# Router scores of a mixture-of-experts layer: ScalarE's sigmoid in place of exponential, clamped add and reciprocal

## The chip, the cores and the metric

The kernel runs on one NeuronCore of a Trainium2 chip, in one launch. The metric is the device time of one execution in microseconds (us), the median of three. Durations of single instructions are given in ns or us as the profile gives them. Engines: PE is TensorE (matmul), PEld its weight loads, DVE is VectorE, ACT is ScalarE, POOL is GpSimd, SP is SyncE, which here only issues DMAs.

## The reference, cut to what matters

The layer is an attention block followed by a mixture of experts, each behind a layer norm and a residual. There are T = 2048 tokens of width 128, 64 experts in 8 groups of 8, and 8 experts taken for each token.

```python
def _route(x, gate_w, gate_bias):
    T = x.shape[0]
    logits = x @ gate_w.T
    scores = jax.nn.sigmoid(logits)
    scores_for_choice = scores + gate_bias[None, :]
    grp = scores_for_choice.reshape(T, NG, E // NG)
    group_scores = jnp.sum(jax.lax.top_k(grp, 2)[0], axis=-1)
    _, gidx = jax.lax.top_k(group_scores, TOPK_GROUP)
    gmask = jnp.zeros((T, NG), dtype=scores.dtype).at[jnp.arange(T)[:, None], gidx].set(1.0)
    emask = jnp.repeat(gmask, E // NG, axis=1)
    masked = jnp.where(emask > 0, scores_for_choice, 0.0)
    _, topk_idx = jax.lax.top_k(masked, TOP_K)
    topk_w = jnp.take_along_axis(scores, topk_idx, axis=1)
    topk_w = topk_w / (jnp.sum(topk_w, axis=-1, keepdims=True) + 1e-20)
    topk_w = topk_w * ROUTED_SCALE
    ...

x = x + attention(_layernorm(x))
x = x + ffn(_layernorm(x))      # routed experts by rw, plus a shared expert
```

The attention is a complex-valued one: queries and keys of 8 heads are normalised, "entangled" in three steps, and for each token the 8 heads attend to each other (a "pattern" of 8x8 magnitudes, a softmax over it for four circuits, magnitudes clipped to 1e-6..1).

## The kernel before, in words

The 2048 tokens are four chunks of 512, and a chunk is four tiles of 128 tokens, one token per partition. The order of the work on each engine is written out by hand; semaphores join the engines, and an engine runs its own list strictly in order.

**Front part, up to about 280 us.** A software pipeline over chunks: in one stage, chunk f is projected, encoded and entangled, chunk b = f-1 goes through pattern and softmax, and chunk w = f-2 is weighed, mixed, put through the output projection, normalised a second time and routed. After the four stages an epilogue finishes the last two chunks. Keys, queries and values go through DRAM to be laid out anew; SP issues these loads in order, and `kbd` is the tile that holds the keys as TensorE's pattern products (L1753) read them.

**Routing of a chunk** is split over the engines. TensorE computes the logits (L1841) from the transposed second norm (L1696 transposes, ScalarE copies at L1515). ScalarE computes `el = exp(-logits)` into the tile `lg` (`sigmoid`, L1584). VectorE's `scores` (L1155) clamps this to 3e38, adds 1 (L1159), takes the exact reciprocal (L1160), and adds the gate bias (L1161). `groups` (L1164, 18 small operations) finds the groups taken, `experts_picked` (L1198) the eight experts and their weights; it reads the score tile once more at L1213. Then `places` turns the picks into slot rows, and GpSimd scatters the normalised tokens to these rows in DRAM, 32 indirect DMAs for each chunk (L99).

The four routing blocks stand at different places in VectorE's list, always with the score of a chunk first:

1. Chunk 0: `scores(0)` closes the stage of f = 2; behind it, in the stage of f = 3, come the clamps and signs of magnitudes 0 and 1 (`amplitudes`, L1142 and L1143), the projection (L1050), and only after the encoding `groups` and `experts_picked(0)`.
2. Chunk 1: `scores(1)` closes the stage of f = 3, and `groups`, `experts_picked(1)` and the clamps of chunk 2 follow at once. TensorE's pattern products of chunk 3 wait for the first of these clamps, since it frees their PSUM bank.
3. Chunk 2: `scores(2)`, then the clamps of magnitudes 0 and 1 of chunk 3, then `groups` and the rest.
4. Chunk 3: `hidden(0)`, `scores(3)`, `hidden(1)`, `groups`, ...: the routing stands between the first tile steps.

ScalarE's list has, around each score, the magnitudes of another chunk (`magnitudes`, L1578) and a table load wherever the next function's table isn't the one that is loaded. The compiler puts these loads in.

**Tile steps, from about 278 us.** The 16384 routed rows (8 for each token) and their padding are 128 slot tiles, taken four at a time in 64 steps. A step loads its slot rows (SP, L383, the first when the scatters of the first half have landed), transposes them (L627), multiplies by gate and up weights (L646), applies silu (ScalarE, L447) and the product (VectorE, `hidden`, L512), transposes back (L657), multiplies by the down weights (L666) and stores the rows (SP, L387). GpSimd gathers them back for each token (L427, 128 indirect DMAs, a ring of 32 rows), in an order in which the rows of late steps come late; VectorE adds them, weighted, to the residual (L543). The shared expert runs behind the last step, and the stores of the output end the program.

The lines that set the order where the change is:

```python
pe.wait_ge(amp_ready, b * 4 - 3)           # pattern(b, 0): the first clamp of chunk b-1
scores(w)                                  # last in a VectorE stage
groups(); experts_picked(NCHUNK - 3)       # ahead of amplitudes(NCHUNK - 2, k), k = 0..3
hidden(0, 0); scores(NCHUNK - 1); hidden(1, 1); groups(); hidden(2, 0); experts_picked(NCHUNK - 1)
pool.wait_ge(groups_stored, awaited[k])    # GpSimd's gather, each fourth
```

Of the kernel before, what the change touches and what calls it, by code (L numbers as in the profile page):

```python
# [11 lines left out]
ALU = mybir.AluOpType  # L12
ACT = mybir.ActivationFunctionType
# [3 lines left out]
P = 128  # L17
# [4 lines left out]
S = CHUNK // P  # L22
# [4 lines left out]
NE, NI, NG, TOPG, TOPK = 64, 88, 8, 4, 8  # L27
# [8 lines left out]
ROUND = 1.5 * 2.0 ** 23  # L36
PI_SAFE = 3.1415925
TAKEN = -3.0e38
EXP_MAX = 3.0e38


HALVES = 2
# [47 lines left out]
def has_before(n):  # L90

    return not (isinstance(n, int) and n == 0)
# [49 lines left out]
def attention(nc, x_rows, wqkv_d, bqkv_d, wout_d, bout_d, qw_d, phase_d, gates_d, logit_d,  # L142
              gw_d, gbias_d, v_d, k_d, q_d, y_d, wpack_d, slots_d, out_rows, wall, w_loaded, x, xn2, rw,
              pos, pos8, rows8, tile_col, groups_due, slots_filled, ident, bank):
    with ExitStack() as ctx:
        def sb(name, shape, dt=F32):
            return ctx.enter_context(nc.sbuf_tensor(name, shape, dt))

        def sem(name):
            return ctx.enter_context(nc.semaphore(name))  # L150
# [4 lines left out]
        def front(*shape):  # L155
# [5 lines left out]
            if len(shape) == 1:  # L161
# [106 lines left out]
        at_hi = sb("at_hi", [P, S * 8], U32)  # L268
        at_lo = sb("at_lo", [P, S * 8], U32)
        lg = sb("lg", [P, S, NE])  # L270
        el = lg
        taken_by = lg[:, 0:2, :].rearrange("p s e -> p (s e)")
        score = sb("score", [P, S, NE])
        choice = sb("choice", [P, S, NG, NE // NG])
# [6 lines left out]
        gm = sb("gm", [P, S, NG])  # L281
        masked = sb("masked", [P, S, NE])
        best = sb("best", [P, S, 8])
        rest = e1 = sb("rest", [P, S, NE])
        picked = masked
        wsum = sb("wsum", [P, S])
        wr = sb("wr", [P, S])
# [26 lines left out]
             "pat_ps", "psq_ready", "pt_ready", "ptT_ps", "mb_ready", "mbT_ps", "dm_ready", "ex_ready", "z_sum",  # L314
             "rz_ready", "rz_ps", "pr_ready", "am_ready", "r_ps", "amp_ready", "mix_ps", "mix_ready",
             "y_ps", "x1_ready"))
        (var2, std2, xn2_ready, xn2T_ps, xn2T_ready, lg_ps, el_ready) = (sem(n) for n in (
             "var2", "std2", "xn2_ready", "xn2T_ps", "xn2T_ready", "lg_ps", "el_ready"))
        last8_ps = sem("last8_ps")
        count_ps = sem("count_ps")  # L320
        (tri_ready, sel_ready, count_ready, place_ps, place_ready, rows_ready, tile_e_ready, tile_row_ps,
# [413 lines left out]
        def places_bank(m):  # L735
            return 7 if m == 0 else 5
# [4 lines left out]
        def logits_bank(r):  # L741
            return 5 if r == NCHUNK - 2 else 1
# [121 lines left out]
        def _(pool):  # L864
            c = Chain(pool, pool_s)
            g = nc.gpsimd
# [41 lines left out]
                                   base=0, pattern=[[1, NG], [-1, NG]], channel_multiplier=0))  # L908
            c.link(g.memset(eps[:, 0:1], LN_EPS))
            c.link(g.memset(eps[:, 1:2], 1e-12))  # L910
            g.memset(score[:, :, :], 0.0)
            g.memset(choice[:, :, :, :], 0.0).then_inc(consts, 1)
            for s in range(S):
                for h in range(0, HEADS, HEADS // 2):
# [90 lines left out]
        def _(dve):  # L1005
            v = nc.vector
            c = Chain(dve, dve_s)
# [147 lines left out]
            def scores(r):  # L1155
                if not has_before(r):
                    dve.wait_ge(gw_in, 16 * 2)
                dve.wait_ge(el_ready, r + 1)
                c.link(v.tensor_scalar(e1[:, :, :], el[:, :, :], EXP_MAX, 1.0, ALU.min, ALU.add))  # L1159
                c.link(v.reciprocal(score[:, :, :], e1[:, :, :]))  # L1160
                c.link(v.tensor_tensor(choice[:, :, :, :].rearrange("p s g k -> p s (g k)"), score[:, :, :],  # L1161
                                       gbias[:, :].unsqueeze(1).to_broadcast([P, S, NE]), ALU.add))

# [34 lines left out]
            def experts_picked(w):  # L1198

                carry()  # L1200
                for s in range(S):
                    k = c.step(v.max(best[:, s, :], masked[:, s, :]))
                c.after(k)
                carry()
                for s in range(S):
                    k = c.step(v.match_replace(out=rest[:, s, :], in_to_replace=best[:, s, :],
                                               in_values=masked[:, s, :], imm_value=TAKEN))
                c.after(k)
                if w >= 2:
                    dve.wait_ge(place_ps, w - 1)  # L1210
                v.tensor_scalar(sel[:, w % 2 * S:(w % 2 + 1) * S, :], rest[:, :, :], TAKEN / 2, None, ALU.is_lt)\
                    .then_inc(sel_ready, 1)
                c.link(v.scalar_tensor_tensor(out=picked[:, :, :], in0=rest[:, :, :], scalar=TAKEN / 2,  # L1213
                                              in1=score[:, :, :], op0=ALU.is_lt, op1=ALU.mult))
                c.link(v.tensor_reduce(wsum[:, :], picked[:, :, :], AX.X, ALU.add))
                c.link(v.tensor_scalar(wsum[:, :], wsum[:, :], 1e-20, None, ALU.add))
                c.link(v.reciprocal(wr[:, :], wsum[:, :]))
                c.link(v.scalar_tensor_tensor(out=rw[:, w * S:(w + 1) * S, :], in0=picked[:, :, :], scalar=2.5,
                                              in1=wr[:, :].unsqueeze(2).to_broadcast([P, S, NE]), op0=ALU.mult,
                                              op1=ALU.mult))  # L1220
# [284 lines left out]
        def _(act):  # L1505
            a_ = nc.scalar
# [76 lines left out]

            def sigmoid(r):  # L1584
                act.wait_ge(lg_ps, r + 1)
                a_.activation(el[:, :, :].rearrange("p s e -> p (s e)"), bank[logits_bank(r)][:, 0:S * NE], ACT.Exp,
                              scale=-1.0).then_inc(el_ready, 1)

            def stages(f, b=None, w=None):
                if w is not None:  # L1590
# [85 lines left out]
        def _(pe):  # L1676
# [122 lines left out]
            def weigh(b, r):  # L1799

                if r == 0:
                    pe.wait_ge(v_loaded, b * 256 + 256)
                    pe.wait_ge(am_ready, b + 1)
                    pe.nop(nofuse=True)
                elif isinstance(b, int) and b > 0:
                    pe.wait_ge(el_ready, b)
                for n in range(16):
                    for h in range(2):
                        q, slot, n1, bk = n // 4, n % 4, 16 * r + n, QUARTERS[2 * r + h][1]
                        out = bank[bk][32 * q:32 * q + 32, :].rearrange("p (d e t) -> p e t d", d=D, e=4)  # L1810
                        ins = t.matmul(out[:, slot], am[64 * h:64 * h + 64, n1, :, :].rearrange("p c i -> p (c i)"),  # L1811
                                       vbd[64 * h:64 * h + 64, n1, :, :], start=True, stop=True)
                ins.then_inc(r_ps, 1)
# [31 lines left out]
            def places(m):  # L1845

                bk = bank[places_bank(m)]
                if m == 0:
                    pe.wait_ge(tri_ready, 1)
                    pe.wait_ge(mix_ready, 2)  # L1850
                elif m == 1:
                    pe.wait_ge(state_ready["k"], NCHUNK * 6)
                else:
                    pe.wait_ge(el_ready, m)
                pe.wait_ge(sel_ready, m + 1)
                mine = sel[:, m % 2 * S:(m % 2 + 1) * S, :]
                for i in range(S):
                    ins = t.matmul(bank[counts_bank(m)][:, 0:NE], ones_r[:, :], mine[:, i, :], start=i == 0,
                                   stop=i == S - 1)
                ins.then_inc(count_ps, 1)  # L1860
                t.matmul(bk[:, 0:S * NE], upper_r[:, :], mine.rearrange("p i e -> p (i e)"), start=True, stop=False)
                for i in range(S - 1):
                    ins = t.matmul(bk[:, (i + 1) * NE:S * NE].rearrange("p (i e) -> p i e", e=NE), ones_r[:, :],
                                   mine[:, i:i + 1, :].to_broadcast([P, S - 1 - i, NE]), start=False, stop=i == S - 2)
                ins.then_inc(place_ps, 1)
# [149 lines left out]
```

## Time and profile before

| what | value |
|---|---|
| times of three runs | 530.83, 531.34, 531.69 us; median 531.34 |
| span of the profiled execution (the page gives no other time for it) | 531.3 us |
| TensorE | 430.2 us busy, 81% of the span |
| VectorE | 364.2 us, 69% |
| ScalarE | 270.4 us, 51% |
| GpSimd | 304.3 us, 57% |
| chain that ended last | TensorE 55%, VectorE 23%, DMA 9%, ScalarE 7% |

The span reaches from the first to the last instruction of one execution. The chain that ended last is followed back from the last instruction, at each step to what released it. A busy share is an average over parts with different limits: TensorE's 81% comes mostly from the tile steps. What an operation off the chain is worth has to be read at its own place: what ends last there, and who waits.

### The profile page before, as it was taken

To read this page: it belongs to the slowest core of one execution; us is meant where nothing else is said; L and a number is where in the kernel's file an instruction comes from. 1 tells how busy PE (TensorE), PEld (TensorE's weight loads), DVE (VectorE), ACT (ScalarE), POOL (GpSimd) and SP (SyncE) were. 2 spreads that over 40 slices of the span, in tenths; PEclk is the share of its full clock that TensorE was granted. 3 is DMA by queue.
4 is the path that set the end of the run, shared out by engine and by line. 5 is a ranking of instruction groups with operands and counts; after the bars stand their busy time and mean duration, and the time that the engine had idled before them with its cause. 6 is when DMAs were issued, how large, how long until landed. Compare 5 with 4: busy or idle time off the path is not lost.

```text
span 531.3 us, 12132 instructions
## 1 busy us (share of the span) xinstructions
PE 430.2 (81%) x3688; PEld 350.7 (66%) x3689; DVE 364.2 (69%) x1008; ACT 270.4 (51%) x483; POOL 304.3 (57%) x364
## 2 busy tenths in 40 slices
PE   5494898999988894947438689999999999999930
PEld 2242845874676354837137679999999999997520
DVE  5887255686689898964954935888666666666742
ACT  5882466458635662024115457777656566663200
POOL 8830220023120077777777777877777775777774
PEclk9699589859975898667657989999999999999975
DMA  8239939858892149489582546767777776754142
GB/s 199 48 129 221 257 123 295 109 177 309 229 273 15 41 127 231 88 224 332 170 257 83 156 149 221 232 209 236 217 227 230 226 229 211 228 174 153 43 113 55
DMA packets 107996, 96.20 MB, mean 181 GB/s; under 512 B 34482, under 2 KB 82866, under 8 KB 107954
## 3 DMA queue, kind: packets, MB, share of 16 engines
q1 hardware_dynamic: 94290, 61.95, 43.7%
q0 software_dynamic: 12800, 33.57, 19.2%
q8 instruction: 23, 0.38, 0.3%
q10 hardware_dynamic: 864, 0.14, 0.2%
q14 instruction: 19, 0.16, 0.1%
HBM read 44.25 MB, written 51.38 MB: 180 GB/s over the span
## 4 chain that ended last, share of the span: by engine, by line
PE 55%; DVE 23%; DMA 9%; ACT 7%; issue 4%; SPq 1%; POOL 1%; POOLq 0%; DVEq 0%
PE bank L646 14%; PE bank L666 10%; PE bank L627 5%; PE bank L657 5%; PE bank L1753 4%; DMA yin<-y_rows 2%; PE bank L1733 2%; DMA vbd<-slot_rows,rows 2%; PE bank L1811 2%; DMA y_rows<-mix 1%; PE bank L1821 1%; DVE x L543 1%; DMA kbd<-k_strips 1%; DVE wall L1105 1%; PE bank L1795 1%
## 5 line engine op out<-in xcount | busy, mean ns | idle before, releaser
L99 POOL DMA_INDIRECT slot_rows<-xn,rows x128 | 130.9, 1023 | 70.1 <-issue 38.1
L427 POOL DMA_INDIRECT vbd<-slot_rows,rows x128 | 127.7, 997 | 43.9 <-issue 30.8
L646 PE MATMUL bank<-wall,amp 128*128 x512 | 90.9, 322 | 7.1 <-DVE sh_hid L512 4.3
L646 PEld LDWEIGHTS bank<-wall,amp 128*128 128x128 f32 x512 | 79.5, 196 | 8.5 <-issue 8.3
L924 POOL DMA_DIRECT2D slot_rows<-pos x32 | 17.4, 561 | 91.2 <-ACT wall L1530 56.9
L512 DVE TENSOR_TENSOR sh_hid<-ex,bank 128x176 f32<-128x176 f32 x128 | 42.5, 336 | 37.6 <-ACT ex L447 30.8
L666 PE MATMUL bank<-wall,amp 88*128 x512 | 67.7, 275 | 0.5 <-DVE qs L518 0.5
L666 PEld LDWEIGHTS bank<-wall,amp 88*128 88x128 f32 x512 | 62.4, 192 | 1.3 <-issue 1.2
L438 ACT ACTIVATE amp<-bank 128x512 f32<-128x512 f32 x64 | 38.1, 596 | 32.8 <-PE bank L627 32.8
L447 ACT ACTIVATE ex<-bank 128x176 f32<-128x176 f32 x128 | 40.5, 317 | 24.0 <-PE bank L646 22.8
L1753 PEld LDWEIGHTS bank<-qs,kbd 128*32 128x32 f32 x1024 | 47.0, 208 | 8.4 <-DMA kbd<-k_strips 5.4
L1753 PE MATMUL bank<-qs,kbd 128*32 128x16 f32 x1024 | 47.4, 249 | 5.6 <-DMA kbd<-k_strips 4.5
L543 DVE SCALAR_TENSOR_TENSOR x<-vbd,wk,x (+1 forms) x128 | 38.4, 344 | 15.9 <-DMA vbd<-slot_rows,rows 15.4
L518 DVE COPY qs<-bank 128x512 f32<-128x512 f32 x40 | 27.7, 691 | 28.9 <-PE bank L666 27.4
L453 ACT ACTIVATE amp<-bank 88x512 f32<-88x512 f32 x64 | 38.0, 593 | 9.9 <-PE bank L657 3.4
L627 PE MATMUL bank<-ident,kbd 128*128 128x128 f32 x256 | 40.2, 280 | 0.8 <-ACT amp L438 0.8
L1105 DVE TENSOR_TENSOR wall<-bank,wall 128x512 f32<-128x512 f32 x48 | 31.1, 686 | 14.0 <-ACT wall L1540 6.2
L657 PE MATMUL bank<-ident,sh_hid 128*88 128x128 f32 x256 | 39.3, 277 | 0.0
L627 PEld LDWEIGHTS bank<-ident,kbd 128*128 128x128 f32 x256 | 31.4, 147 | 1.2 <-issue 1.1
L657 PEld LDWEIGHTS bank<-ident,sh_hid 128*88 128x88 f32 x256 | 30.2, 124 | 2.0
L1811 PE MATMUL bank<-vbd,ex 64*32 64x128 f32 x512 | 21.8, 305 | 4.3 <-issue 4.2
L1540 ACT ACTIVATE wall<-wall,ones,gain 128x512 f32<-128x512 f32 x32 | 23.5, 800 | 1.2 <-DVE wall L1092 1.2
(273 smaller groups left out, 711.4 us busy)
## 6 DMA issues: line engine op xcount, KB each, us to landing
slot_rows<-pos POOLq DMA_DIRECT2D x32, 512.0 KB, 5.7
kbd<-slot_rows SPq DMA_DIRECT2D x64, 256.0 KB
slot_rows<-qs SPq DMA_DIRECT2D x64, 256.0 KB
wall<-in_wpack SPq DMA_DIRECT2D x22, 256.0 KB
q_strips<-wall SPq DMA_DIRECT2D x16, 256.0 KB
qs<-q_strips SPq DMA_DIRECT2D x16, 256.0 KB
k_strips<-wall SPq DMA_DIRECT2D x8, 256.0 KB, 3.5
kbd<-k_strips SPq DMA_DIRECT2D x16, 128.0 KB, 6.5
```

The lines of the kernel that those rows point to most:

```text
L99: g.indirect_dma_start(out=slots_d[m // 2][:, :], out_offset=at_k, in_=xn2[:, i, :], in_offset=None)\
L427: nc.gpsimd.indirect_dma_start(out=back[:, m % BACK, :], out_offset=None, in_=slots_d[q // 2][:, :], in_offset=at_k).then_inc(back_in[m % ...
L438: a_.activation(slot_xT[:, r2, :], bank[bk][:, :], ACT.Copy).then_inc(slot_xT_ready, 1)
L447: a_.activation(gate[:, r2, 2 * b:2 * b + 2, :], src[:, :, 0:NI], ACT.Silu).then_inc(gate_ready, 1)
L453: a_.activation(hidT[0:NI, r2, :], bank[6][0:NI, :], ACT.Copy).then_inc(hidT_ready, 1)
L512: v.tensor_tensor(hid[:, r2, 2 * b:2 * b + 2, :], gate[:, r2, 2 * b:2 * b + 2, :], src[:, :, NI:2 * NI], ALU.mult).then_inc(hid_ready, 1)
L543: v.scalar_tensor_tensor(out=to, in0=row, scalar=share, in1=to, op0=ALU.mult, op1=ALU.add)\
L627: ins = t.transpose(bank[bk][:, n * P:(n + 1) * P], slot_x[:, r8, n, :], ident[:, :])
L646: ins = t.matmul(bank[bk + n // 2][:, n % 2 * 2 * NI:(n % 2 + 1) * 2 * NI], slot_xT[:, r4 % 2, n * P:(n + 1) * P], up_cols[:, :, bass.ds(a ...
L657: ins = t.transpose(bank[6][0:NI, n * P:(n + 1) * P], hid[:, r4 % 2, n, :], ident[:, :])
L666: ins = t.matmul(bank[7][:, n * E:(n + 1) * E], hidT[0:NI, r4 % 2, n * P:(n + 1) * P], wall[0:NI, bass.ds(at[n], E)], start=True, stop=True)
L1753: ins = t.matmul(bank[6][32 * n4:32 * n4 + 32, n1 * 16:n1 * 16 + 16], kbd[:, :, :, n].rearrange("p s h -> p s h"), qs[:, :, :, n], start=T ...
```

## The change

ScalarE now computes the sigmoid of the logits straight into the score tile; the tile `lg` is no longer its output, and VectorE's clamped add and reciprocal go. As ScalarE writes the score tile of chunk r while VectorE may still have to read that of chunk r-1 (L1213), a semaphore `score_free` is counted up by that read, and ScalarE waits for it; on VectorE the next operation waits for the same count in place of the step count. `el_ready` becomes `score_set`. GpSimd's fill of the score tile with zeros is left out.

```diff
-EXP_MAX = 3.0e38
...
-        el = lg
...
-        rest = e1 = sb("rest", [P, S, NE])
+        rest = sb("rest", [P, S, NE])
...
-            g.memset(score[:, :, :], 0.0)
             g.memset(choice[:, :, :, :], 0.0).then_inc(consts, 1)
...
             def scores(r):
                 if not has_before(r):
                     dve.wait_ge(gw_in, 16 * 2)
-                dve.wait_ge(el_ready, r + 1)
-                c.link(v.tensor_scalar(e1[:, :, :], el[:, :, :], EXP_MAX, 1.0, ALU.min, ALU.add))
-                c.link(v.reciprocal(score[:, :, :], e1[:, :, :]))
+                dve.wait_ge(score_set, r + 1)
                 c.link(v.tensor_tensor(choice[:, :, :, :].rearrange("p s g k -> p s (g k)"), score[:, :, :],
                                        gbias[:, :].unsqueeze(1).to_broadcast([P, S, NE]), ALU.add))
...
-                c.link(v.scalar_tensor_tensor(out=picked[:, :, :], in0=rest[:, :, :], scalar=TAKEN / 2,
-                                              in1=score[:, :, :], op0=ALU.is_lt, op1=ALU.mult))
+                v.scalar_tensor_tensor(out=picked[:, :, :], in0=rest[:, :, :], scalar=TAKEN / 2,
+                                       in1=score[:, :, :], op0=ALU.is_lt, op1=ALU.mult).then_inc(score_free, 1)
+                dve.wait_ge(score_free, w + 1)
                 c.link(v.tensor_reduce(wsum[:, :], picked[:, :, :], AX.X, ALU.add))
...
             def sigmoid(r):
                 act.wait_ge(lg_ps, r + 1)
-                a_.activation(el[:, :, :].rearrange("p s e -> p (s e)"), bank[logits_bank(r)][:, 0:S * NE], ACT.Exp,
-                              scale=-1.0).then_inc(el_ready, 1)
+                if has_before(r):
+                    act.wait_ge(score_free, r)
+                a_.activation(score[:, :, :].rearrange("p s e -> p (s e)"), bank[logits_bank(r)][:, 0:S * NE],
+                              ACT.Sigmoid).then_inc(score_set, 1)
...
-                    pe.wait_ge(el_ready, b)
+                    pe.wait_ge(score_set, b)
```

First place: VectorE at the score of chunk 0, before (the names are tiles of the program, `dve_steps` is VectorE's own step count).

```order
L1133 TENSOR_TENSOR ex<-ex,bank 128x256 x3
L1159 TENSOR_SCALAR rest<-lg 128x256 [waits el_ready,gw_in]
L1160 RECIPROCAL score<-rest 128x256 [waits dve_steps]
L1161 TENSOR_TENSOR choice<-score,gbias 128x256 [waits dve_steps]
L1142 TENSOR_SCALAR amp<-amp 128x512 [waits abs_ready,dve_steps]
```

The same place of the changed kernel, whose lines are a few lower:

```order
L1130 TENSOR_TENSOR ex<-ex,bank 128x256 x3
L1156 TENSOR_TENSOR choice<-score,gbias 128x256 [waits score_set,gw_in]
L1139 TENSOR_SCALAR amp<-amp 128x512 [waits abs_ready,dve_steps]
```

Two operations are gone, and the bias add waits for ScalarE itself. It is the same at the other three scores.

Second place: ScalarE from the score of chunk 1 to the exponentials of the last chunk, before.

```order
L1586 ACT_TABLE_LOAD
L1586 ACTIVATE lg<-bank 128x256 [waits lg_ps]
L1578 ACTIVATE amp<-bank 128x512 [waits r_ps] x4
L1582 ACTIVATE mix<-bank 128x512 [waits mix_ps]
L1558 ACTIVATE psq<-bank 128x512 [waits pat_ps]
L1566 ACTIVATE ex<-dm,coef 128x32x8 [waits dm_ready]
```

The same place of the changed kernel:

```order
L1584 ACT_TABLE_LOAD [waits score_free]
L1584 ACTIVATE score<-bank 128x256 [waits lg_ps]
L1574 ACTIVATE amp<-bank 128x512 [waits r_ps] x4
L1578 ACTIVATE mix<-bank 128x512 [waits mix_ps]
L1554 ACTIVATE psq<-bank 128x512 [waits pat_ps]
L1562 ACT_TABLE_LOAD
L1562 ACTIVATE ex<-dm,coef 128x32x8 [waits dm_ready]
```

One table load comes in, ahead of the exponentials, and the wait for `dm_ready` stays on the operation behind it. The load ahead of the score has the new wait. No other row of ScalarE's list comes or goes; that of the four loads ahead of the scores and of the one ahead of the silu of tile step 0 is as before.

## Rows read from the trace of the kernel before

**Rows 1.** Chain that ended last, first and second routing block (start us, us, what).
```profile
144.88 0.30 DVE rest L1159
...
201.07 0.30 DVE rest L1159
...
203.19 0.44 DVE choice L1161
...
213.93 5.86 PE bank L1753 x125
```

**Rows 2.** The same chain, third and fourth routing block.
```profile
249.34 0.61 ACT amp L1578
...
275.34 1.12 PE bank L1696 x4
...
286.14 2.29 PE bank L646 x8
...
288.46 0.33 ACT ex L447
288.81 0.34 DVE sh_hid L512
```

**Rows 3.** GpSimd's timeline (start us, us, engine, line, operation, [idle before <- what ended it]).
```profile
184.70 1.08 POOL L99 DMA_INDIRECT slot_rows<-xn,rows  x1 [31.35 <-DVE rows L1285]
...
447.76 0.95 POOL L427 DMA_INDIRECT vbd<-slot_rows,rows  x1 [4.46 <-DVE x L543]
...
524.93 0.95 POOL L427 DMA_INDIRECT vbd<-slot_rows,rows  x1 [0.30 <-issue]
```

**Rows 4.** Single lines: count, duration in ns (min/median/max), first and last start.
```profile
L1160 DVE RECIPROCAL score<-rest x4: 1753/1754/1754, 145.2 to 286.1; 128x256 f32<-128x256 f32 x4
L1586 ACT ACTIVATE lg<-bank x4: 383/383/383, 144.4 to 283.3; 128x256 f32<-128x256 f32 x4
```

**Rows 5.** VectorE's timeline behind the first score, and behind the third.
```profile
146.99 0.42 DVE L1161 TENSOR_TENSOR choice<-score,gbias 128x256 f32<-128x256 f32 x1
147.45 0.43 DVE L1142 TENSOR_SCALAR amp<-amp 128x512 f32<-128x512 f32 x1
...
250.05 0.43 DVE L1142 TENSOR_SCALAR amp<-amp 128x512 f32<-128x512 f32 x1 [0.65 <-ACT amp L1578]
```

**Rows 6.** ScalarE's timeline around the first score.
```profile
143.09 1.28 ACT L1586 ACT_TABLE_LOAD   x1
144.39 0.38 ACT L1586 ACTIVATE lg<-bank 128x256 f32<-128x256 f32 x1
145.23 1.08 ACT L1578 ACTIVATE amp<-bank 128x512 f32<-128x512 f32 x2 [0.46 <-PE bank L1811]
```

**Rows 7.** The tile `kbd` from 200 to 214 us: issues of the key loads, and their landing.
```profile
L824 SPq DMA_DIRECT2D kbd<-k_strips x4: 465/658/1105, 202.6 to 205.1; - x4
...
DMA to landing us min/median/max: 6.2/6.4/6.5
```

**Rows 8.** ScalarE's timeline, last chunk's pattern, exponentials and second norm.
```profile
226.97 0.60 ACT L1558 ACTIVATE psq<-bank 128x512 f32<-128x512 f32 x1 [4.04 <-PE bank L1753]
232.58 1.70 ACT L1566 ACTIVATE ex<-dm,coef 128x256 f32<-128x256 f32 x4 [5.01 <-DVE dm L1122]
...
262.37 1.28 ACT L1510 ACT_TABLE_LOAD   x1
272.68 0.20 ACT L1510 ACTIVATE stdb<-rt 128x4 f32<-128x4 f32 x1 [9.03 <-DVE rt L1023]
```

**Rows 9.** The DMA queue's timeline: the first slot loads of the tile steps.
```profile
271.17 6.49 SPq L383 DMA_DIRECT2D kbd<-slot_rows  x9
```

**Rows 10.** DMA issues of the whole span: count, KB each, median us from issue to landing.
```profile
k_strips<-wall SPq DMA_DIRECT2D x8, 256.0 KB, 3.5
```

**Rows 11.** Stretches: length, busy us (instructions) of each engine, granted TensorE clock, DMA.
```profile
310.00:315.00 5.00, 4.60 (x24) 4.34 (x23) 0.69 (x3) 1.82 (x4) 3.87 (x4) 0.66 0.34 113
315.00:320.00 5.00, 5.00 (x42) 4.95 (x41) 1.06 (x4) 3.94 (x9) 3.87 (x4) 1.00 0.64 200
```

More of the change, by code:

```diff
@@ L316, in attention @@
              "y_ps", "x1_ready"))
-        (var2, std2, xn2_ready, xn2T_ps, xn2T_ready, lg_ps, el_ready) = (sem(n) for n in (
-             "var2", "std2", "xn2_ready", "xn2T_ps", "xn2T_ready", "lg_ps", "el_ready"))
+        (var2, std2, xn2_ready, xn2T_ps, xn2T_ready, lg_ps, score_set, score_free) = (sem(n) for n in (
+             "var2", "std2", "xn2_ready", "xn2T_ps", "xn2T_ready", "lg_ps", "score_set", "score_free"))
         last8_ps = sem("last8_ps")
@@ L1853, in places @@
                 else:
-                    pe.wait_ge(el_ready, m)
+                    pe.wait_ge(score_set, m)
                 pe.wait_ge(sel_ready, m + 1)
```

## The prediction, made before the changed kernel ran

> **What bounds the kernel now.** I read the chain of waits first, then the timelines of VectorE, ScalarE, GpSimd and the DMA queue around each of the four routing blocks, then the tail. Busy shares mislead here: TensorE is busiest over the span (table above), but in the first 310 us the engines take turns, and a block of routing is a long row of small VectorE operations that TensorE waits for. The chain of waits shows it: for the first block it passes from VectorE's clamped add at 144.88 to the bias add, and for the second from 201.07 through the reciprocal, the bias add at 203.19 and the rest of the block to TensorE's pattern products at 213.93 [rows 1]. The third and fourth block also run on VectorE, but there the chain comes in *behind* the scores: from a ScalarE magnitude at 249.34, and from a ScalarE silu at 288.46 [rows 2].
>
> The end is set by GpSimd's gathers: the last 60 are issued one behind the other from 447.76 to 524.93 [rows 3]. The first of these 60 waited 4.46 us. In the program it waits there for the count of stored slot groups (L420) and for a row that VectorE's adds have freed (L423), and both go by TensorE's tile steps. So what the front gains reaches the end if the tile steps start earlier by it, and GpSimd can follow.
>
> **The change, part by part.** *Removed from VectorE*, four times: the clamped add and the reciprocal. The reciprocal takes 1754 ns in all four calls, four times what the bias add beside it takes [rows 1, 4]. From the start of the clamped add to the start of the bias add it is 146.99 - 144.88 = 2.11 us in the first block and 203.19 - 201.07 = 2.12 us in the second [rows 1, 5]. What it is worth is decided block by block.
>
> *First block.* The bias add, 0.42 us long [rows 5], then starts at 144.88 and ends at 145.30. Behind it in VectorE's queue stands the clamp of magnitude 0 (L1142), which started at 147.45 [rows 5] with its input long ready. ScalarE starts that magnitude only at 145.23, released by TensorE [rows 6]. From the start of such a magnitude to the clamp it is 250.05 - 249.34 = 0.71 us [rows 2, 5], so the clamp can start at 145.94 and not at 145.30. Gain: 147.45 - 145.94 = **1.51 us**, between nothing and 2.11. Behind it VectorE and ScalarE answer each other without a pause that a transfer ends, up to the second block.
>
> *Second block.* ScalarE's score, the bias add and the whole block follow each other on VectorE; no other engine is asked before the clamp that releases TensorE at 213.93. Gain: **2.12 us**, if the keys are there. Their four loads are issued up to 205.1 and land 6.2 to 6.5 us later [rows 7], at 211.3 to 211.6. They follow VectorE's last state product of the first block's stage, so they move by 1.51 to 209.8 to 210.1; TensorE would want them at 213.93 - 3.63 = 210.30. They are there, by 0.2 to 0.5 us.
>
> *Third block.* VectorE is done with its bias add before the magnitude of 249.34 is, and already idles 0.65 us for it ahead of the clamp at 250.05 [rows 2, 5]: gain 0.
>
> *Fourth block.* The scores stand between the hidden products of tile steps 0 and 1. The second product of step 1 starts at 288.81, behind ScalarE's silu of 288.46 [rows 2], and the routing goes on behind it. VectorE would only wait there: gain 0, and at most 1.1 us, half of the 2.29 that TensorE's products of that step take (286.14, [rows 2]), if a higher granted clock halved them and the silu came sooner.
>
> *ScalarE.* Sigmoid takes Exp's place on the same 128x256 tile. No row has a Sigmoid; I take Exp's 383 ns. Bounds are 0.20 us (a 128x4 Sqrt) and 1.70 / 4 = 0.43 (Exp on 128x256 with a scale from memory) [rows 8]: -0.2 to +0.05 us in each of the two blocks that count. The four table loads ahead of it stay, as does the one for silu behind the last.
>
> *A table load is added*, ahead of the last chunk's exponentials (second place under the change): the Exp table that the second block's score left there is now gone. ScalarE is done with the pattern squares at 226.97 + 0.60 = 227.57 and idles 5.01 us until VectorE's difference lets it start at 232.58. A load isn't held by the wait of the operation behind it: the one at 262.37 ran at once, and its Sqrt started at 272.68 after 9.03 us of idling [rows 8]. So 1.28 us fit into 5.01: cost 0. The Trainium skill (ScalarE: Activation LUTs, What ACT_TABLE_LOAD costs) puts a switch to another set at some 2.66 us, about half of it a drain, and asks (Table sets: the hidden batching unit) to batch calls by set, not by function, which this change does less of. On the price the trace doesn't agree: the load at 143.09 took 1.28 us and its operation started at 144.39 [rows 6], 0.02 us behind it. By the figure of the Trainium skill the load would still fit and the sum stay 527.7; what it would make of a load that isn't hidden stands with rival 2.
>
> *Added waits.* ScalarE's score of a chunk now waits until VectorE has read the chunk before from the score tile. The first block has given its row numbers by 184.70 [rows 3], ahead of the second's scores at 201.07; the second block ends by 213.93, ahead of the third's magnitudes at 249.34; a block takes 213.93 - 201.07 = 12.9 us, so the third ends by some 263, and the transposes that feed the fourth start at 275.34 [rows 1, 2]. So none of the three waits lasts, and nothing queues behind them. VectorE's wait for its own reading takes the place of an equal one. *GpSimd's* fill of the score tile goes from its start-up, where nothing on the chain waits for it: 0.
>
> *Does the rest follow?* GpSimd's scatters begin at 184.70 when VectorE has the first row numbers [rows 3]; they move by 1.51 alone, since the 64 scatters of the first half are issued back to back. So the first slot load (issued at 271.17, [rows 9]) moves to 269.7. A strip load of 256 KB lands in 3.5 us [rows 10]: at 273.2. TensorE comes to it after the transposes of 275.34 [rows 2], which take 1.12 us: at 276.46 - 3.63 = 272.8. Up to 0.4 us may be lost here; I take 0, since the load's own first transposes ran without a gap before. In the tail GpSimd lags the tile steps by 3.63 - 1.51 = 2.12 us, and the wait of 4.46 at 447.76 [rows 3] has room for it.
>
> **Sum.** 531.3 - 1.51 - 2.12 = 527.7 us for the profiled execution. For its time the profile gives the span alone; it lies 0.04 under the median of the three runs (531.34), so the forecast for the median is **527.7 us**.
>
> **Rivals.**
> 1. *A transfer holds the second block's gain.* If the keys don't move with VectorE (their landing is set by the DMA engines), TensorE starts at 211.5 and not 210.30: 1.2 us lost, 528.9 us; with 0.4 at the first slot load, 529.3. For it: the margins are 0.2 to 0.5 us. Against: the loads are issued behind VectorE's products. Chance 0.12.
> 2. *The added table load isn't hidden.* Then 1.28 us come back ahead of the exponentials: 529.0 us. For it: in the first chunk the program has the wait on the load itself; here it stands on the operation. Chance 0.03. By the 2.66 us of the Trainium skill (ScalarE: Activation LUTs, What ACT_TABLE_LOAD costs) it would be an estimated 530.3.
> 3. *Nothing arrives.* VectorE's time turns into a wait in the first two blocks too, as in the last two: 531.3 us. For it: half the blocks do so. Against: the chain passes through the reciprocal in the first two. Chance 0.08. That the change doesn't do what it says is no case: the order of instructions shows both operations gone.
> 4. *Slower: TensorE's clock.* The pause before the tile steps changes place, and stretches at the lower level (1.2 GHz) fall into the tile steps. Price: from 310 to 315 us, at a mean granted clock of 0.66, TensorE ran 24 matmuls, and 42 in the next five at 1.00 [rows 11]: 18/42 of 5 us = 2.1 us for one such stretch, its other pauses counted in. Two such stretches eat the gain and a third makes it slower: 527.7 + 6.3 = 534.0 us. For it: the level did fall at this place after pauses. Against: the change shortens TensorE's pauses. Chance 0.03.
> 5. *More than forecast.* The fourth block gives its 1.1 us too: 526.6 us. For it: how far the clock had fallen there depends on where TensorE's pauses lie, and they move. Against: the pause ahead of the first tile step is as long as before. Chance 0.06.
>
> **How the numbers follow.** The forecast has 0.68: 527.7 with 526.9 to 528.6 around it. About 0.2% (1.1 us) is what a measurement of this kernel can tell from no change, so faster takes the forecast and rivals 1, 2 and 5: 0.89; same is rival 3: 0.08; slower rival 4: 0.03. The range goes from 526.0 (rival 5 with the low bound for Sigmoid, 526.2, and some of the runs' scatter) to 529.8 (both losses of rival 1 with the high bound for Sigmoid, 529.4, and 0.4 of scatter): it leaves out rivals 3 and 4, 0.11 in all, and the edges of 5.
>
> **What would show it.** In the changed profile VectorE should have 8 operations and some 4 x 2.05 = 8.2 us less; the bias add should follow ScalarE's score by 0.1 us in blocks one and two; VectorE should idle some 0.6 us ahead of the first clamp, and some 2 us more than now ahead of the third block's and in tile step 1; the pattern products of 213.93 should start near 210.3, the transposes of 275.34 near 271.7; a load should stand at about 224 in an idle ScalarE; GpSimd's wait of 4.46 should shrink to about 2.3. Wrong would be: the pattern products released by the keys, the exponentials by the load, or a time over 530.3.

## The result, and the profile after

The changed kernel takes 525.37 us (median of six runs, 524.41 to 527.38) against 531.36 for the kernel before (six runs, 529.07 to 534.22): a ratio of 0.9888, 95% interval 0.9858 to 0.9919, or 6.0 us with 4.3 to 7.5. The forecast was a gain of 3.6 us and 527.7, in a range from 526.0 to 529.8. The sign was right; the gain was two thirds larger than forecast, and the time lies 0.6 us below the range. A second measurement gave 0.9885 (0.9854 to 0.9917).

The first line of the page on the changed kernel: VectorE has eight operations fewer than the 1008 before, ScalarE one more than its 483 (the added load), and TensorE as many as before.

```profile
PE 428.5 (82%) x3688; PEld 349.5 (67%) x3689; DVE 354.9 (68%) x1000; ACT 270.1 (51%) x484; POOL 303.1 (58%) x363
```

Sigmoid takes what Exp took, 383 ns [rows 4], and the four table loads ahead of the scores stand where they stood (single lines; count, ns as min/median/max, first and last start):

```profile
L1584 ACT ACT_TABLE_LOAD  x4: 1283/1283/1283, 143.0 to 274.2; - x4
L1584 ACT ACTIVATE score<-bank x4: 383/383/384, 144.3 to 277.4; 128x256 f32<-128x256 f32 x4
```

VectorE's timeline of the changed kernel at the four scores (start us, us, then in brackets the idle time ahead and what ended it):

```profile
144.79 0.43 DVE L1156 TENSOR_TENSOR choice<-score,gbias 128x256 f32<-128x256 f32 x1 [3.46 <-ACT score L1584]
145.84 0.43 DVE L1139 TENSOR_SCALAR amp<-amp 128x512 f32<-128x512 f32 x1 [0.62 <-ACT amp L1574]
...
198.76 0.42 DVE L1156 TENSOR_TENSOR choice<-score,gbias 128x256 f32<-128x256 f32 x1 [0.78 <-ACT score L1584]
...
243.04 0.43 DVE L1156 TENSOR_TENSOR choice<-score,gbias 128x256 f32<-128x256 f32 x1 [2.91 <-ACT score L1584]
244.65 0.51 DVE L1139 TENSOR_SCALAR amp<-amp 128x512 f32<-128x512 f32 x1 [1.18 <-ACT amp L1574]
...
282.21 0.34 DVE L510 TENSOR_TENSOR sh_hid<-ex,bank 128x176 f32<-128x176 f32 x1 [1.82 <-ACT ex L445]
283.31 0.34 DVE L510 TENSOR_TENSOR sh_hid<-ex,bank 128x176 f32<-128x176 f32 x1 [0.77 <-ACT ex L445]
```

In the first block VectorE now idles 0.62 us for the magnitude, and the clamp that started at 147.45 [rows 5] starts at 145.84. In the third it waits 1.18 us where it waited 0.65 [rows 5]. In the fourth it waits 1.82 and 0.77 us for the silu of tile step 1, in place of the work that is gone.

The chain that ended last (start us, us, what), at the places of [rows 1, 2]:

```profile
145.14 0.61 ACT amp L1574
...
198.34 0.39 ACT score L1584
...
209.35 5.86 PE bank L1751 x123
...
243.94 0.61 ACT amp L1574
...
269.75 1.11 PE bank L1694 x4
...
280.30 2.64 PE bank L644 x8
```

The pattern products start at 209.35 and not at 213.93, the transposes at 269.75 and not at 275.34. That is 4.58 and 5.59 us earlier, where 3.63 was forecast for both. The added load and what follows it, in ScalarE's timeline:

```profile
223.32 1.28 ACT L1562 ACT_TABLE_LOAD   x1
228.13 1.70 ACT L1562 ACTIVATE ex<-dm,coef 128x256 f32<-128x256 f32 x4 [3.53 <-DVE dm L1119]
```

The load ran while ScalarE had nothing to do, and the exponentials were released by VectorE, 3.53 us behind the load's end: it cost nothing. In the tail GpSimd's first wait, 4.46 us at 447.76 before [rows 3], is now 1.50 us, less than the forecast 2.3:

```profile
441.31 0.95 POOL L425 DMA_INDIRECT vbd<-slot_rows,rows  x1 [1.50 <-DVE x L541]
```

Of the surplus, 0.95 us are there at the pattern products already. Where the next 1.0 us came from shows at the third block. The mixing products of chunk 3 (L1811 before, L1809 after), on which the magnitude waits, in both kernels; the stretch's length, busy us (instructions) of each engine, TensorE's granted clock, DMA share and GB/s. Before:

```profile
245.20:251.20 6.00, 5.93 (x128) 5.33 (x128) 3.59 (x6) 2.70 (x4) 4.48 (x6) 0.72 1.08 332
```

After:

```profile
241.40:245.80 4.40, 4.38 (x128) 4.12 (x128) 1.54 (x3) 2.68 (x4) 3.46 (x4) 1.00 1.07 328
```

The same 128 products took 5.93 us at a granted clock of 0.72 and 4.38 us at 1.00.

### The profile page after: what moved, and what is told of

It is laid out like the page before. It is cut to its first block, busy times and chain, and to the rows that moved or that the text cites. A ratio compares the mean times of both kernels' runs of the same rounds, so it can differ in the third digit from the quotient of the medians.

```text
span 524.7 us, 12127 instructions
## 1 busy us (share of the span) xinstructions
PE 428.5 (82%) x3688; PEld 349.5 (67%) x3689; DVE 354.9 (68%) x1000; ACT 270.1 (51%) x484; POOL 303.1 (58%) x363
## 4 chain that ended last, share of the span: by engine, by line
PE 55%; DVE 23%; DMA 10%; ACT 5%; issue 4%; POOL 1%; SPq 1%; ACTq 0%; DVEq 0%; POOLq 0%
PE bank L644 15%; PE bank L664 11%; PE bank L625 5%; PE bank L655 5%; PE bank L1751 4%; DMA vbd<-slot_rows,rows 3%; DMA yin<-y_rows 2%; PE bank L1731 2%; DVE x L541 2%; PE bank L1809 2%; PE bank L1819 1%; DMA y_rows<-mix 1%; DVE wall L1102 1%; PE bank L1793 1%; DMA kbd<-k_strips 1%
## 5 line engine op out<-in xcount | busy, mean ns | idle before, releaser
L1809 PE MATMUL bank<-vbd,ex 64*32 64x128 f32 x512 | 20.3, 287 | 3.9 <-issue 3.8
```

## The experiments

The kernel before differs from one measurement to the next (531.4, 534.3, 533.3 and 531.9 us), so times are compared as ratios to the kernel before that was run beside them.

| kernel | median us | before beside it | ratio, 95% interval |
|---|---|---|---|
| the change | 525.37 | 531.36 | 0.9888 (0.9858 to 0.9919) |
| the change again | 525.32 | 533.28 | 0.9885 (0.9854 to 0.9917) |
| VectorE's work back in block 1 | 531.48 | 534.25 | 0.9942 (0.9906 to 0.9978) |
| back in block 2 | 529.63 | 534.25 | 0.9911 (0.9880 to 0.9942) |
| back in block 3 | 527.95 | 534.25 | 0.9892 (0.9850 to 0.9934) |
| back in block 4 | 527.37 | 534.25 | 0.9866 (0.9831 to 0.9901) |
| back in all four | 531.75 | 533.28 | 0.9977 (0.9951 to 1.0003) |
| back in block 1, TensorE's pause filled | 526.78 | 531.85 | 0.9900 (0.9867 to 0.9933) |
| groups split | 521.72 | 533.28 | 0.9826 (0.9796 to 0.9857) |
| hidden products early | 524.14 | 531.85 | 0.9872 (0.9830 to 0.9913) |

The runs of one kernel lie 3 to 8 us apart from the lowest to the highest, so most of what follows is read from stretches of the profiled executions, one for each row of the second table: the time between the starts of the same two VectorE operations. A is from the probabilities of chunk 1 (139.91 in the changed kernel) to the first clamp of block 1; B from there to the first operation on the groups; C to the picks (`sel`); D to the first controls (L1089); E from the probabilities of chunk 2 to the first clamp behind block 2; F from the start of the second norm of chunk 2 (its statistics, tile `st`) to the first clamp of block 3; G from the hidden product of tile step 0 to that of step 6.

| us in stretch | A | B | C | D | E | F | G |
|---|---|---|---|---|---|---|---|
| before | 7.45 | 12.43 | 9.32 | 8.86 | 15.88 | 17.52 | 27.13 |
| before again | 7.46 | 12.63 | 8.80 | 8.82 | 15.73 | 17.44 | 26.41 |
| back in all | 7.46 | 12.60 | 9.18 | 8.94 | 15.88 | 17.20 | 27.84 |
| back in 1 | 7.45 | 12.64 | 9.30 | 8.89 | 13.60 | 16.50 | 26.91 |
| back in 2 | 5.93 | 12.38 | 9.51 | 7.83 | 15.72 | 17.56 | 27.83 |
| back in 3 | 5.93 | 12.56 | 8.57 | 7.83 | 13.59 | 17.57 | 28.12 |
| back in 4 | 5.93 | 12.49 | 8.70 | 7.88 | 14.17 | 16.50 | 27.61 |
| after | 5.93 | 12.34 | 8.63 | 8.94 | 13.61 | 16.56 | 27.50 |
| after again | 5.93 | 12.26 | 8.48 | 7.83 | 13.60 | 16.50 | 27.38 |
| back in 1, filled | 7.46 | 12.60 | 8.81 | 7.84 | 13.59 | 16.51 | 27.45 |
| work behind the picks | 5.93 | 12.26 | 8.41 | 10.91 | 14.19 | 17.67 | 26.93 |
| groups split | 5.93 | 12.30 | 8.52 | 7.83 | 13.60 | 16.50 | 24.87 |
| hidden early | 5.93 | 12.41 | 8.63 | 7.83 | 13.60 | 16.50 | 26.01 |

**VectorE's work put back, one block at a time.** The edit, with the block's number (0 to 3) in place of `k`:

```diff
                 dve.wait_ge(score_set, r + 1)
+                if r in (k,):
+                    c.link(v.tensor_scalar(rest[:, :, :], score[:, :, :], 3.0e38, 1.0, ALU.min, ALU.add))
+                    c.link(v.reciprocal(rest[:, :, :], rest[:, :, :]))
...
```

> The changed kernel, with VectorE's clamped add and reciprocal put back at the score of chunk 0 alone (into a scratch tile that nobody reads, so the result is the same). Theory A (the prediction's terms for the blocks; the rest of the gain is a matter of one execution): 1.5 us slower than the changed kernel, 525.4 + 1.5 = 526.9 us. Theory B (VectorE and ScalarE also run quicker behind the first block when they run earlier, ahead of the burst of value loads): 1.5 + 0.7, 527.6 us. Rival C (the gain is not from VectorE's two operations): 525.4.

> The same at the score of chunk 1 alone. Theories A and B: 2.1 us slower, 527.5 us. Rival C: 525.4.

> The same at the score of chunk 2 alone. Theory A: VectorE would have idled for the magnitude, 0: 525.4 us. Theory B: TensorE's mixing products ran at 2.4 GHz in the changed kernel and the magnitude comes sooner, so VectorE's two operations are on the path there; the clamp of 244.65 would start at 243.04 + 2.12 + 0.43 = 245.6: 0.9 us slower, 526.3 us.

> The same at the score of chunk 3 alone. Theories A and B: VectorE idles 1.82 and 0.77 us there for ScalarE's silu, so 0: 525.4 us. Rival D (the tile steps gained because VectorE was free): 0.6 to 1.1 us slower, 526.0 to 526.5 us.

Block 1 costs 1.52 us in A, as forecast, but about 1.0 more in D and, less clearly, some 0.4 in C; its time comes 3.1 us under the kernel before (0.0058 of 534.25; 1.2 to 5.0 by the interval), so it gives up about half of the change's gain. Neither theory had that much. Block 2 costs 2.1 us in E. Block 4 costs nothing in G, and rival D falls. Block 3 costs 1.1 us in F, close to theory B's 0.9. The times alone show a loss for block 1 only: the intervals of blocks 2, 3 and 4 hold the change's own 0.9885, so what these three cost rests on the stretches. VectorE's timeline there, with the work put back:

```profile
241.69 0.37 DVE L1157 TENSOR_SCALAR rest<-score 128x256 f32<-128x256 f32 x1 [2.91 <-ACT score L1587]
242.10 1.75 DVE L1158 RECIPROCAL rest<-rest 128x256 f32<-128x256 f32 x1
243.89 0.42 DVE L1159 TENSOR_TENSOR choice<-score,gbias 128x256 f32<-128x256 f32 x1
244.35 0.43 DVE L1139 TENSOR_SCALAR amp<-amp 128x512 f32<-128x512 f32 x1
```

The clamp has no idle time ahead of it: VectorE itself is late, since the mixing products took 4.38 us here too. The kernel with the work back in block 2 shows the other half of it: no work in block 3, but mixing products of 5.94 us.

```profile
247.22 0.43 DVE L1159 TENSOR_TENSOR choice<-score,gbias 128x256 f32<-128x256 f32 x1 [2.91 <-ACT score L1587]
250.39 0.43 DVE L1139 TENSOR_SCALAR amp<-amp 128x512 f32<-128x512 f32 x1 [2.74 <-ACT amp L1577]
```

VectorE idles 2.74 us and F stays at 17.56. So in F either the slower clock or VectorE's work is enough for 17.2 us and more, and only without both it is 16.5. The products took their 4.38 us in eight of the thirteen executions. The five with more are the four that have VectorE's work in block 2, and the one with the work behind the picks (below). So, but for that one, the slower clock went with block 2's work and not with block 3's; what lowers it is not shown.

**Both kernels again, and the work back everywhere.** The last has the edit above for all four.

> The changed kernel again, on the chip that the others of this call share. Theory A (the forecast's 3.6 us, the rest one execution's luck): 3.6 us below the kernel before, ratio 0.993. Theory B (the forecast left out gains behind the first block and in the third): some 6 us below, ratio 0.989. In the trace VectorE should idle near 0.6 us ahead of the first clamp again; if the mixing products of chunk 3 again take 4.4 us and not 5.9, their higher clock belongs to the change, otherwise to the execution.

> The kernel before, profiled once more, to see which stretches differ from one execution to the next without any change. Theory A: the stretch from the probabilities of chunk 1 (140.00) to the first products that VectorE makes of the squared states (178.06) again takes 38.1 us; theory that the difference of 2.2 us to the changed kernel's 35.8 there is scatter: 36 to 37 us. The mixing products of chunk 3: 5.9 us again if their lower clock belongs to this kernel, 4.4 if it's chance.

> The changed kernel with VectorE's clamped add and reciprocal put back at all four scores, into a scratch tile. Sigmoid, the added table load, the new waits and the missing fill stay. Theory that VectorE's two operations are the whole gain: as slow as the kernel before, ratio 1.000. Rival (Sigmoid, the table loads or the new waits cost or give something by themselves): 1 us or more beside it.

The change is worth 6 us again, and A to F of the kernel before come back within 0.6 us (D and F within 0.1) in its one run of 533.19 us. All four put back give 0.9977, and the interval holds 1.000: VectorE's two operations are most of the gain and may be all of it, as what Sigmoid, the loads, the waits and the missing fill are worth together lies between a loss of 0.2 and a gain of 2.6 us. The mixing products are at 1.2 GHz for a part of the time in both executions of the kernel before and at 2.4 GHz in both of the changed one, so the expectation's test speaks for the change and not for chance.

**The clock behind block 1.** Three products that nobody reads go into TensorE's pause, in the kernel with the work back in block 1.

```diff
                 entangle(f, 0)
+                if w == 1:
+                    for n in range(3):
+                        t.matmul(bank[3][:, :], ident[:, :], xnT[:, :], start=True, stop=True)
                 if b is not None:
                     pattern_max(b)
                 if w is not None:
                     circuits(w)
```

> The kernel with VectorE's two operations put back at the score of chunk 0, and three products of 128x512 that nobody reads in TensorE's list ahead of its wait of 3.48 us for the pattern squares of chunk 2 (into a PSUM bank that is free there). They do no work of the layer. Theory (about 1.0 of the 3.0 us that the first block was worth is TensorE's clock: after that pause the circuits' products ran at 1.2 GHz, in 1.94 us for the eight rows, after the shorter pause of 1.2 to 1.6 us at 2.4 GHz, in 1.07): the circuits' products take 1.07 us, the stretch from the picks of chunk 0 to the first products of the squared states takes 7.8 us and not 8.9, and the time lies 1.0 us under that of the kernel without the three products (ratio to before 0.992 against 0.994). Rival (VectorE's lateness itself, not the clock): 1.94 and 8.9 stay, no difference in time.

TensorE's timeline at this pause in the kernel before:

```profile
173.88 0.58 PE L1765 MATMUL bank<-ident,pt 128*128 128x128 f32 x2 [3.46 <-DVE pt L1111]
174.39 1.94 PE L1821 MATMUL bank<-amp,circ_sum 128*32 128x512 f32 x8
```

With the work back in block 1, without the three products:

```profile
175.89 0.61 PE L1766 MATMUL bank<-ident,pt 128*128 128x128 f32 x2 [3.48 <-DVE pt L1108]
176.43 1.94 PE L1822 MATMUL bank<-amp,circ_sum 128*32 128x512 f32 x8
```

With them (L1899 is theirs; the row takes in three products ahead of them):

```profile
168.33 2.74 PE L1899 MATMUL bank<-wall,ident 128*128 128x512 f32 x6
172.05 0.41 PE L1766 MATMUL bank<-ident,pt 128*128 128x128 f32 x2 [0.98 <-DVE pt L1108]
172.39 1.07 PE L1822 MATMUL bank<-amp,circ_sum 128*32 128x512 f32 x8
```

And in the changed kernel, run again:

```profile
168.89 0.41 PE L1763 MATMUL bank<-ident,pt 128*128 128x128 f32 x2 [1.15 <-DVE pt L1108]
169.23 1.07 PE L1819 MATMUL bank<-amp,circ_sum 128*32 128x512 f32 x8
```

As the theory said: 1.07 us and not 1.94, and D is 7.84 and not 8.89, with VectorE's work where it was. The granted clock is 0.50 in 176.4 to 178.4 us without the three products, and 1.00 in 172.4 to 173.4 with them. So 1.0 us of the first block's gain is TensorE's clock, where it shows: VectorE came earlier, and TensorE's pause for it fell from some 3.5 us to 1.2. Ahead of the long pause the granted clock was 0.50, it was 1.00 within it (173.0 to 175.8 us), and behind it 0.50 again; in the changed kernel, run again, it rose from 0.50 to 1.00 at the short pause and stayed there. The Trainium skill (TensorE: Matmul & The Clock Gate, HAM oscillation — how this bites in real kernels) tells of waits between bursts of products, there for DMAs, that start the next burst at the lower clock, and advises to order the loop so that the engine does not wait between them. The trace agrees: 1.94 us behind a wait of 3.48, 1.07 behind 1.15. Over the thirteen executions the eight rows took 1.94 us behind all five pauses of 3.11 to 3.49 us, and 1.06 to 1.14 behind seven of the eight of 0.98 to 2.19. The eighth is the profiled execution of the changed kernel itself: there the clock had not yet risen, the products took 1.94 us behind a pause of 1.34, and D was 8.94. The ratio fell from 0.9942 to 0.9900, in the direction of the expected 0.992; its interval does not part them.

**The same work behind the picks.** Two lines behind `experts_picked(0)`; they read the masked scores.

```diff
                     experts_picked(0)
+                    c.link(v.tensor_scalar(rest[:, :, :], masked[:, :, :], 3.0e38, 1.0, ALU.min, ALU.add))
+                    c.link(v.reciprocal(rest[:, :, :], rest[:, :, :]))
```

> The changed kernel with the same 2.1 us of VectorE work put in behind the picks of chunk 0, not ahead of the bias add. Theory (about 0.5 of the first block's 3.0 us is that VectorE's small operations run longer when they fall beside ScalarE's copies): from the first operation on the groups to the picks it takes 8.6 us, as in the changed kernel, and not 9.3. Rival (this differs from one execution to the next): anything from 8.5 to 9.5. In both, the pause of TensorE behind it grows to some 3.5 us and its products there run at 1.2 GHz.

C takes 8.41 us, as the theory said. D, which now holds the added work, takes 10.91, and the pause of 3.11 us in it has the products at 1.94 us behind it, as both theories expected. But C was 9.51 with the work back in block 2 alone, which lies behind C, and 8.80 in a second execution of the kernel before: what C gave lies within what it differs by itself. Inconclusive. (One run, 532.60 us; the kernel before beside it 531.85.)

**The fourth block's time used.** The first six operations on the groups go ahead of the hidden product of step 1.

```diff
-            def groups():
+            def groups(part=None):
...
             scores(NCHUNK - 1)
+            groups(0)
             hidden(1, 1)
-            groups()
+            groups(1)
             hidden(2, 0)
```

> The changed kernel, with the first six of the eighteen operations that find the groups of chunk 3 put ahead of the hidden product of tile step 1, where VectorE now idles 1.82 us. Theory that the fourth block's gain was lost to the wait for the silu and not to something behind it: TensorE's wait of 2.55 us for the hidden product of tile step 2 shrinks by 1.6, to some 1.0 us, and the time falls by 1.6 us under the changed kernel's. Rival (what stands behind takes it up, the clock or the next wait): no difference.

TensorE's timeline at the gate and up products of step 3, which wait for the hidden product of step 2, in the changed kernel:

```profile
289.82 1.93 PE L644 MATMUL bank<-wall,amp 128*128 x8 [2.55 <-DVE sh_hid L510]
```

With the groups split:

```profile
286.05 1.46 PE L644 MATMUL bank<-wall,amp 128*128 x8 [1.11 <-DVE sh_hid L510]
...
290.53 1.46 PE L644 MATMUL bank<-wall,amp 128*128 x8 [0.38 <-DVE sh_hid L510]
...
295.44 0.86 PE L644 MATMUL bank<-wall,amp 128*128 x4 [1.69 <-DVE sh_hid L510]
```

The wait shrinks by 1.44 us, and G by 2.5, as the products behind it also ran at the higher clock (1.46 us and not 1.93). 521.72 us beside 525.32: this is the fastest version measured, ahead of both kernels. So the time freed in the fourth block could be used, and the order of VectorE's list had kept it from TensorE. The gain of 3.6 us is more than the 1.6 expected from the wait; G has 2.5 of it, and the split was not tried on the kernel before.

**More of the same.** The hidden products of steps 1 to 4 go into the routing of chunk 3, each to where its silu is done.

```diff
-            hidden(1, 1)
-            groups()
-            hidden(2, 0)
-            experts_picked(NCHUNK - 1)
-            hidden(3, 1)
-            slots(3)
-            hidden(4, 0)
+            groups(lambda: hidden(1, 1), lambda: hidden(2, 0))
+            experts_picked(NCHUNK - 1, lambda: hidden(3, 1))
+            slots(3, lambda: hidden(4, 0))
```

> The changed kernel with the hidden products of tile steps 1 to 4 moved up into the routing of chunk 3, each to where its silu is done (behind the sixth and the thirteenth operation on the groups, behind the picks, behind the jumps). Theory that TensorE's waits for them are what is left on the path there: its waits of 1.11, 0.38 and 1.69 us at the steps 2 to 4 of the version with one part moved shrink to near 0, and the time falls by up to 3 us under that version's (ratio 0.9826), to some 0.977. Rival (the routing of chunk 3 then holds the scatters or the directory of the tile steps): no gain over that version, or a loss.

No gain over the simple split, as the rival said (the two intervals overlap, so a loss is not shown by the times). TensorE's timeline:

```profile
288.06 0.60 PE L1860 MATMUL bank<-sel,ones_r 128*128 128x64 f32 x4 [1.18 <-DVE sel L1212]
...
293.15 1.46 PE L644 MATMUL bank<-wall,amp 128*128 x8 [0.58 <-DVE sh_hid L510]
...
298.47 0.59 PE L1872 MATMUL bank<-ident,tile_e 128*1 128x128 f32 x2 [2.54 <-DVE tile_e L1312]
...
300.81 2.55 PE L644 MATMUL bank<-wall,amp 128*128 x8
```

The waits for hidden products are gone or shorter, but TensorE then waits 1.18 us for the picks and 2.54 us for the tile numbers, which are VectorE's routing itself, and the products behind that run at 1.2 GHz (2.55 us and not 1.46). G is 26.01, 1.1 us worse than with the simple split.

## Why the prediction was wrong in size, by its own steps

- *What bounds.* Right: the gain came where the chain passed through VectorE's clamped add and reciprocal, and putting them back everywhere takes it away.
- *First block, 1.51 us.* The term itself was right: 7.45 to 5.93 in A, with ScalarE's magnitude as the next bound, 0.62 us of idle time where 0.6 was forecast. **The step that failed** is the sentence behind it, that from there to the second block VectorE and ScalarE only pass the gain on. TensorE waits for VectorE once more ahead of the circuits, and D gave 1.0 us more through its clock, in all executions without the work in block 1 but two: the profiled one of the changed kernel, and the one with the work behind the picks. C may have given 0.4 more; that stays open.
- *Second block, 2.12 us.* Right: 2.2 in E, and rival 1 cost nothing. It was close: the weight loads ahead of the pattern products are put down to the keys' landing in the changed kernel (1.07 us at 209.32). But the products start 0.84 us behind the start of the sign operation (L1140 at 208.51) that frees their bank, and 0.83 before (L1143 at 213.10), so VectorE still set the time.
- *Third block, 0.* **Wrong**: 17.2 to 17.6 us with the work and, in seven of nine executions, 16.5 without it in F, some 1.0 us. VectorE's 0.65 us of idle time was real, but it was measured against mixing products of 5.93 us. With those at 4.38 us VectorE would have been the later one. The step took the other side's time as fixed, and the 2 us more of idle time that it expected there were 0.53 (0.65 to 1.18).
- *Fourth block, 0.* Right: VectorE waits for the silu, and G did not move. Rival 5 put its surplus here, at the wrong place.
- *Sigmoid, the added load, the waits.* Right: 383 ns as for Exp, a load in idle time, and no wait of a score for its tile. On the price of a load the trace still differs from the figure of the Trainium skill (ScalarE: Activation LUTs, What ACT_TABLE_LOAD costs): the load at 143.01 took 1.28 us and its operation started at 144.30.
- *Rival 4, the clock.* The right mechanism with the wrong sign. It was told as a loss alone, with a chance of 0.03, and its own argument (the change shortens TensorE's pauses) is what made it a gain ahead of the circuits. The stretch at 0.66 from 310 us [rows 11], seen in both executions of the kernel before, did not vanish: in the changed kernel one of 0.66 lies at 290 to 295 us, and 309 to 314 are at 1.00.
- *The sum.* A, D, E and F give 1.5 + 1.0 + 2.2 + 1.0 = 5.7 us, as most executions show them, near the 6.0 measured. The two profiled executions, before and changed, add up otherwise: of 531.3 - 524.7 = 6.6 us, A gave 1.5, C 0.7, D nothing, E 2.3 and F 1.0, and 1.1 lie behind tile step 6 (218.9 us from its hidden product to the end before, 217.8 changed; 219.2 and 218.0 when both ran again). That last term was not traced to a cause, so the near agreement of 5.7 and 6.0 is no proof of the sum. The range went wrong with the two terms that were put at nothing, as no case held a gain of more than 4.7 us. The base was off as well: every later execution has a time 1.8 us above its span, so the profiled execution of the kernel before, with a span of 531.3, took an estimated 533.1 us and was no median one. This does not touch the difference.

Open: what C gave; what lowers the clock at the mixing products of chunk 3 where block 2's work is back; where the 1.1 us behind tile step 6 come from; and why TensorE's lower level reached into the state products behind D in four of the thirteen executions, with VectorE's work and without it, and made that stretch 1.6 to 3.2 us longer (20.3 to 21.9 us from the first controls to the probabilities of chunk 2, and 18.7 in the other nine). It is a large part of the scatter seen.

## What to carry to other kernels

An idle time of a few tenths ahead of an operation proves that work in front of it is free only as long as the other side keeps its time; where that side is TensorE at a granted clock under 1.00, work out the step at the full clock as well, and put the difference into the range. Shortening what TensorE waits for pays twice if the pause was long enough to cost it the higher level, so look at the products *behind* each pause that shrinks. A block that gives nothing may only stand wrong in its engine's list: the time freed ahead of the silu was worth nothing until six operations were moved into it.

## What the runs showed of the hardware

- The eight rows of the circuits' products took 1.94 us at a granted clock of 0.50 and 1.07 us at 1.00; three products without use in the pause ahead of them were enough to change it.
- ScalarE ran a table load at 223.32 us for an operation that had to wait until 228.13: this load did not wait with its operation, whose wait stood on the operation alone.
- Sigmoid and Exp of 128x256 f32 both took 383 ns on ScalarE; VectorE's reciprocal of that size took 1.75 us, whether it wrote to another tile or in place.
